# Normed rows turned by one DMA transpose per chunk, with a rearranged start and a shorter last column block

**Profile.** One profiled execution on the slowest core, in us unless ns is written; L12 is line 12 of the kernel. 1 busy time (PEld: TensorE's weight loads), 2 busy tenths in 40 slices (PEclk: granted clock), 3 DMA queues, 4 the chain that ended last, 5 costly groups with the idle time before them and its releaser, 6 DMA issues.

```text
span 635.1 us, 23120 instructions; the slowest of 8 cores (631.2 to 635.1 us)
## 1 busy us (share of the span) xinstructions
PE 599.5 (94%) x9525; PEld 558.0 (88%) x9525; DVE 481.5 (76%) x1533; ACT 376.0 (59%) x1211; POOL 266.6 (42%) x430
## 2 busy tenths in 40 slices
PE   2999999999999899999999999999999999999964
PEld 1798888888878779999999999999999999999533
DVE  5689998888669977677767777767777767777896
ACT  4787888886459964555445544445444445444482
POOL 3579888887835422322222222222222222222291
PEclk9999999999999999999999999999999999999996
DMA  6611011100000000000000000000000000000005
GB/s 166 202 49 35 22 32 34 34 19 1 2 1 2 2 2 3 4 3 3 4 2 4 3 3 4 2 4 2 4 3 2 4 3 4 2 3 4 2 0 152
DMA packets 12396, 13.08 MB, mean 21 GB/s; under 512 B 1656, under 2 KB 11262, under 8 KB 12032
## 3 DMA queue, kind: packets, MB, share of 16 engines
q1 hardware_dynamic: 11232, 11.04, 6.2%
q10 hardware_dynamic: 1056, 0.52, 0.3%
HBM read 9.20 MB, written 2.36 MB: 18 GB/s over the span
## 4 chain that ended last, share of the span: by engine, by line
PE 57%; DVE 4%; issue 1%; ACT 0%; DVEq 0%
PE bank L1395 29%; PE bank L71 28%; DVE w L1546 1%; DVE sums L1574 1%; PE bank L1429 1%; DVE inc L1551 1%; DVE cpair L1492 0%; DVE cpair L1487 0%; DVE inc L1555 0%; ACT gi L1286 0%; DVE hop L1501 0%; DVE sums L1577 0%; DVE hop L1497 0%; DVEq L1589 0%; ACT tc L1294 0%
## 5 line engine op out<-in xcount | busy, mean ns | idle before, releaser
L1395 PE MATMUL bank<-hop,whh 128*128 128x72 f16 x5712 | 205.7, 198 | 1.0 <-DVE hop L1497 0.9
L1395 PEld LDWEIGHTS bank<-hop,whh 128*128 128x128 f16 x5712 | 200.6, 100 | 2.7 <-DVE hop L1497 2.1
L71 PE MATMUL bank<-xr_words,wih 128*128 128x216 f16 (+3 forms) x2016 | 200.8, 252 | 1.8 <-issue 1.0
L71 PEld LDWEIGHTS bank<-xr_words,wih 128*128 128x128 f16 x2016 | 174.8, 97 | 2.5 <-issue 2.4
L1286 ACT ACTIVATE gi<-bank 128x144 f32<-128x144 f32 x240 | 56.7, 288 | 150.4 <-PE bank L1395 149.3
L1487 DVE SCALAR_TENSOR_TENSOR cpair<-gi 128x72 f32<-128x72 f32 x240 | 50.0, 235 | 89.8 <-ACT gi L1286 89.8
L1168 POOL TENSOR_TENSOR hid<-fo,tc 128x72 f32<-128x72 f32 x128 | 48.4, 399 | 149.1 <-ACT tc L1294 149.1
L1492 DVE TENSOR_TENSOR_SCAN cpair<-fo,cpair 128x144 f32<-128x144 f32 x240 | 97.2, 447 | 0.0
L1168 POOL TENSOR_TENSOR warm_h<-fo,tc 128x72 f32<-128x72 f32 x112 | 41.4, 386 | 127.1 <-ACT tc L1294 127.1
L1294 ACT ACTIVATE tc<-cpair 128x72 f32<-128x72 f32 x240 | 64.4, 268 | 30.9 <-DVE cpair L1492 20.9
L1289 ACT ACTIVATE fo<-bank 128x144 f32<-128x144 f32 x240 | 73.4, 306 | 5.7
(11 more groups left out here) (170 smaller groups left out, 753.0 us busy)
## 6 DMA issues: line engine op xcount, KB each, us to landing
xc<-x SPq DMA_DIRECT2D x16, 256.0 KB, 2.8
out<-inc SPq DMA_DIRECT2D x7, 256.0 KB, 3.8
xr_words<-w_ih SPq DMA_DIRECT2D x1, 1024.0 KB
xr_words<-w_hh SPq DMA_DIRECT2D x1, 1024.0 KB, 7.1
wun_both<-w_spline SPq DMA_DIRECT2D x3, 256.0 KB, 5.4
rows<-txt SPq DMA_DIRECT2D x2, 256.0 KB, 7.5
ekT_both<-w_ih SPq DMA_DIRECT2D x1, 512.0 KB
out<-inc ACTq DMA_DIRECT2D x2, 256.0 KB, 4.4
```

The source lines that it names most:

```text
L71: return pe.matmul(gate_view(bank)[:, g, :, segs], wih[:, wp, kc, half * 4 + pair * 2 + g, :], xr[:, xp, kc, l0:l0 + GROUP, k0 + segs.star ...
L1395: last = pe.matmul(gates(s, half, m // 2)[:, m % 2, k, :], whh[:, part[0], kc, half * 4 + m, :], hop[:, par, part[1], kc, :], start=False, ...
```

**Old kernel.**

| what | us |
|---|---|
| time before, median of 3 runs (range) | 638.02 (637.83 to 638.81) |
| the profiled execution's own time | 637.45 |
| its span (slowest core; all cores 631.2 to 635.1) | 635.1 |
| 70 to 90 us of the span, busy: PE / DVE / ACT / POOL | 20.00 / 18.50 / 16.68 / 16.48 |
| granted TensorE clock in that stretch | 1.00 |
| LDWEIGHTS and MATMUL on bank from `un` (L676), 25 to 110 us | 40 matmuls, 6.1 busy |
| copy of `p_uT` to the high part (L498), mean of one | 0.591 |

**Task.**

```python
# tokenizer: x (4, 256, 64, 64) -> 4096 rows of 256 per batch element
base_out = einsum('blc,ec->ble', silu(x_flat), W_base) + b_base
spline = sigmoid(x_flat[..., None] * bases)           # 3 bases per channel
h = base_out + einsum('blk,ek->ble', spline_flat, W_spline) + b_spline
h = concatenate([h, txt], axis=1)                     # 4608 rows
# linear attention on layernorm(h), then rmsnorm
xn = rmsnorm(layernorm(h), g_pre)
q, k, v = split(xn @ w_qkv, 3)                        # 4 heads of 32
q = softmax(q, over features) * SCALE; k = softmax([mem_k, k], over tokens)
out = (k @ v^T)^T @ q                                 # context, then per token
h = h + rmsnorm(out @ w_out + b_out, g_out) + layernorm(h)
# LSTM over 4608 tokens on layernorm(h), then a gated running sum
lstm_out = lstm(layernorm(h))
w = argmax(lstm_out @ W_lin.T + b_lin) * lstm_out
inc = cumsum(w, tokens)
h = h + 2 * lstm_out + (inc - w) * fw_att + (inc[-1] - inc) * bw_att
```

**Change tried.** It has four parts. The first 16 chunks are no longer turned by TensorE: ScalarE copies `un` to an f16 high part in token order, VectorE makes the low part from it, and ScalarE then issues one DMA transpose of both (256 KB) into `unT`, after the first of three groups of spline tanh; the last two chunks stay on TensorE. TensorE's query turns go ahead of the key, query and value products. At the start, the weights are split in fewer steps, another engine scales `wba`, the loads are reordered, the tanh table is loaded early and 16 spare matmuls run first. At the end, the last column block takes two VectorE steps in place of three, reading two terms that ScalarE leaves in PSUM, and 18 spare matmuls run ahead of the turns.

```diff
-        unT = sb("unT", [P, 2, HALVES * CH], F16)
+        unT = sb("unT", [P, TPC, 2, HALVES, P], F16)
+        un16 = sb("un16", [P, TPC, 2, E], F16)
...
+        TURNED = C - 2
...
             def rows_high(c):
-                act.wait_ge(uT_psum, c + 1)
+                if c < TURNED:
+                    act.wait_ge(un_ready, c + 1)
+                    reach(act, uT_in, 16 * c)
+                    act.activation(un16[:, :, 0, :], un[c % 2][:], ACT.Copy).then_inc(uhi_ready, 1)
+                else:
+                    act.wait_ge(uT_psum, c - TURNED + 1)
+                    act.wait_ge(v_psum, c)
+                    act.activation(unT_half(0), p_uT_half(), ACT.Copy).then_inc(uhi_ready, 1)
+
+            def rows_turned(c):
+                act.wait_ge(ulo_ready, c + 1)
                 reach(act, v_psum, c)
-                act.activation(unT[:, 0], p_uT[:], ACT.Copy).then_inc(uhi_ready, 1)
+                act.dma_start_transpose(unT[:].rearrange("p t a h k -> p (t a h) k"),
+                                        un16[:].rearrange("p t a e -> p (t a e)")).then_inc(uT_in, 16)
             def splines(k, c):
+                if c >= 0:
+                    rows_high(c)
                 act.wait_ge(x_in[k % 2], 16 * (k // 2 + 1))
...
                     if n == 0 and c >= 0:
-                        rows_high(c)
+                        rows_turned(c)
...
+            act.activation(first_tanh[:], ones[:, 0:1], ACT.Tanh)
             splines(0, -1)
+            act.wait_ge(wba_in, 16)
+            act.activation(wba[:], wba[:], ACT.Copy, scale=0.5 * W_SCALE).then_inc(wba_ready, 1)
...
+            for _ in range(16):
+                pe.matmul(p_v[:], ones16[:], ones16[:].unsqueeze(1).broadcast_to([P, 4, P]), start=True, stop=True)
             for i in range(C - 1):
                     tokens(k, 0)
-                if i >= 1:
-                    turned_rows(i - 1)
...
                     tokens(k, 1).then_inc(tok_psum, 1)
+                if i >= 2:
+                    turned_queries(i - 2)
                 if i >= 1:
                     keys_queries_values(i - 1)
-                if i >= 2:
-                    turned_queries(i - 2)
...
             def rows_low(c):
                 dve.wait_ge(uhi_ready, c + 1)
-                dve.tensor_tensor(unT[:, 1], p_uT[:], unT[:, 0], ALU.subtract).then_inc(uT_ready, 1)
+                if c < TURNED:
+                    dve.tensor_tensor(un16[:, :, 1, :], un[c % 2][:], un16[:, :, 0, :], ALU.subtract).then_inc(ulo_ready, 1)
+                else:
+                    dve.tensor_tensor(unT_half(1), p_uT_half(), unT_half(0), ALU.subtract).then_inc(uT_ready, 1)
...
                 normed_rows(c)
+                if i != 1:
+                    rows_low(c)
...
                     take(i - CT)
-                rows_low(c)
...
             act.wait_ge(tot_ready, 1)
+            act.activation(p_incs[:], inc[:, cols(N - 1)], ACT.Identity, bias=totb[:, 0:1], scale=fmb[:, 0:1])\
+                .then_inc(last_step, 1)
...
+            spare(18, p_part[0])
             for m, n in enumerate(TURNS):
...
-            dve.scalar_tensor_tensor(sums[:, last], w[(N - 1) % AHEAD][:], nfw[:, 0:1], sums[:, last], ALU.mult, ALU.add)\
+            dve.scalar_tensor_tensor(sums[:, last], w[(N - 1) % AHEAD][:], nfw[:, 0:1], p_twice[:], ALU.mult, ALU.add)\
                 .then_inc(last_step, 1)
-            dve.wait_ge(last_step, 1)
-            dve.scalar_tensor_tensor(sums[:, last], inc[:, last], fmb[:, 0:1], sums[:, last], ALU.mult, ALU.add)\
-                .then_inc(last_step, 1)
-            dve.wait_ge(tot_ready, 1)
             dve.wait_ge(last_step, 2)
-            dve.tensor_scalar(sums[:, last], sums[:, last], totb[:, 0:1], None, ALU.add).then_inc(last_part, 1)
+            dve.tensor_tensor(sums[:, last], p_incs[:], sums[:, last], ALU.add).then_inc(last_part, 1)
```

More of the change, by code:

```diff
@@ L113, in token_phase @@
         gpre = sb("gpre", [P, HALVES])
-        bias_rows = sb("bias_rows", [1, 2, E])
         tok_bias = sb("tok_bias", [P, E])
@@ L124, in token_phase @@
         first_sig = sb("first_sig", [P, 1])
+        first_tanh = sb("first_tanh", [P, 1])
         mem_e = sb("mem_e", [P, MEM])
@@ L186, in token_phase @@
         gate_bias = squares[0:1].rearrange("o t e -> o (t e)")
+        bias_rows = [cw[0:1], cwg[0:1]]
         wlast = ekT_both[:].rearrange("p a t d -> p (a t d)")
@@ L222, in token_phase @@
         uhi_ready = sem("uhi_ready")
+        ulo_ready = sem("ulo_ready")
+        uT_in = sem("uT_in")
         silu_ready = sem("silu_ready")
@@ L309, in by_segment, with unT_half, p_uT_half @@
             return p_w[:].rearrange("p (k l) -> p l k", l=LSEG)
+        TURNED = C - 2
+        def unT_half(part):
+            return unT[:, :, part].rearrange("p t h k -> p h t k")
+        def p_uT_half():
+            return p_uT[:].rearrange("p (h t k) -> p h t k", h=HALVES, t=TPC)
         def slot(c):
@@ L318, in copied, with load_text @@
             return (eT_act if COPIES[n] == "s" else eT_dve), COPIES[:n + 1].count(COPIES[n])
+        def load_text(eng, c):
+            eng.dma_start(rows[:, tiles(c), :], txt[chunk(c - CI), :].rearrange("(t p) d -> p t d", p=P))\
+                .then_inc(txt_in[c - CI], 16)
         block = ctx.enter_context(nc.Block())
@@ L333, in _ @@
                 sp.dma_start(wsp32[:, j], w_spline[:, j]).then_inc(wsp_in[j], 16)
+            sp.dma_start(gpre[:], g_pre).then_inc(wqkv_in, 16)
+            load_text(sp, CI)
             sp.dma_start(wba[:], w_base).then_inc(wba_in, 16)
[L336 to L343, removed]
+            sp.dma_start(wqkv32, w_qkv).then_inc(wqkv_in, 16)
+            for dst, src in ((bias_rows[0], b_spline), (bias_rows[1], b_base)):
                 sp.dma_start(dst, src).then_inc(bias_rows_in, 16)
             load_x(1)
-            load_text(CI + 1)
+            load_text(sp, CI + 1)
             load_x(2)
@@ L352, in _ @@
             sp.dma_start(hh_bias[:], b_hh).then_inc(lstm_in, 16)
-            sp.wait_ge(wqkv_ready, 1)
+            sp.wait_ge(wqkv_ready, HALVES)
             sp.dma_start(gate_bias, b_ih).then_inc(lstm_in, 16)
@@ L423, in _ @@
             pool.wait_ge(consts, 8 + HEADS)
-            pool.wait_ge(wba_in, 16)
-            pool.tensor_scalar(wba[:], wba[:], 0.5 * W_SCALE, None, ALU.mult).then_inc(wba_ready, 1)
-            pool.wait_ge(wba_ready, 1)
             splines_low(0)
@@ L514, in splines @@
                     if n == 0 and c >= 0:
-                        rows_high(c)
+                        rows_turned(c)
+            act.wait_ge(consts, 3)
+            act.activation(first_tanh[:], ones[:, 0:1], ACT.Tanh)
             act.wait_ge(hbase_ready, 1)
             splines(0, -1)
+            act.wait_ge(wba_in, 16)
+            act.activation(wba[:], wba[:], ACT.Copy, scale=0.5 * W_SCALE).then_inc(wba_ready, 1)
             act.wait_ge(gpre_ready, 1)
+            act.wait_ge(wqkv_in, 2 * 16)
             for h in range(HALVES):
-                act.activation(wqkv32[:, h, :], wqkv32[:, h, :], ACT.Copy, scale=gpre[:, h:h + 1]).then_inc(wqkv_step, 1)
-            act.wait_ge(wqkv_step, HALVES)
-            act.activation(wqkv[:, 0], wqkv32, ACT.Copy).then_inc(wqkv_step, 1)
+                act.activation(wqkv[:, 0, h, :], wqkv32[:, h, :], ACT.Copy, scale=gpre[:, h:h + 1]).then_inc(wqkv_step, 1)
             def keys(c):
@@ L560, in _ @@
                     rows_high(i - 1)
+                    rows_turned(i - 1)
             act.wait_ge(kneg_early, 2)
@@ L641, in tokens @@
                 out, tok = p_tok[k % 2][:, chunk(t, E)], chunk(t, P)
-                if t == 0:
+                if t == 0 and k > 0:
                     pe.wait_ge(silu_ready, k + 1)
[L644 to L647, removed]
@@ L648, in tokens, with base @@
-                for j, h, wp, sp in products:
[L649 to L655, removed]
+                def base():
+                    for h in range(HALVES):
+                        mm = pe.matmul(out, slu[k % 2][:, h, tok], wba[:, h, :], start=(h == 0 and k > 0),
+                                       stop=(h == HALVES - 1 and k == 0))
+                    return mm
@@ new lines, in tokens @@
+                if k > 0:
+                    base()
+                if k == 0:
+                    products = [(j, h, wp, sp) for j in SPLINES for wp, sp in PARTS[:2] for h in range(HALVES)]
+                    products += [(j, h, *PARTS[2]) for j in SPLINES for h in range(HALVES)]
+                else:
+                    products = [(j, h, wp, sp) for j in SPLINES[:1] for wp, sp in PARTS for h in range(HALVES)]
+                    products += [(j, h, wp, sp) for wp, sp in PARTS for j in SPLINES[1:] for h in range(HALVES)]
@@ L656, in tokens @@
+                for j, h, wp, sp in products:
+                    n = SPLINES.index(j)
+                    if t == 0 and h == 0 and k == 0:
                         if (wp, sp) == PARTS[0]:
```

(65 more changed lines are left out.)

2 lines of the change are left out of this document (removed).

**Effect.** The kernel now needs 3.1% more time.

The changed kernel takes 657.39 us (median of 4 runs, 656.8 to 659.52), the kernel before 638.21 us on the same chip; the ratio is 1.0306 with a 95% interval of 1.0281 to 1.0330. The profiled execution has a span of 655.2 us on its slowest core and 648.1 us on its fastest. In some executions of any of these kernels the cores of one die are granted a lower TensorE clock and take longer; times are compared without them where that matters.

The account below looks back on a forecast made before the run. The prediction took a loop from norm through the DMA turn and queries to the next norm, 9.6 us a chunk, to bound the front. 638 + 20 (front) - 6 (start and end) = 652 us, range 627 to 684.

Parts of the forecast that it names:

- TensorE would lose its place as the engine that sets the pace: Front: TensorE, without idle time before, stops being the limit; removing its transposes from 16 chunks is worth at most 7 us.
- a loop through norm, high part, low part, turn, products and queries: Front: each chunk's norm waits for the previous chunk's queries; 9.1 us summed, 9.6 us a chunk estimated, 1.3 us more.
- The prediction's sum: Front chunk period: 3.5 us products to normed rows, 2.8 to the issue, 2.8 us for the turn; together 9.1 us.
- the 0.5 on top: Front chunk period: the estimate was put at 9.6 us after a sum of 9.1, a transpose being hardly quicker than a copy.
- The size of the turn: DMA transpose in the front: no row of its own, taken from a plain 256 KB load that needs 2.8 us to land.
- Its hold on ScalarE's queue: Issue of the turn in the front: a store issued by ScalarE holds its queue 0.8 us, with 3.3 us free in 20.
- The start, where 2 to 3 us were expected: Kernel start: the new start should give 2 to 3 us.
- The end, where 3 to 4 were expected: Last block: two short steps of 0.7 us shorten its sum to about 1.5 us; 3 to 4 us reach the end.
- The predicted 20 us of loss in the front: Front: 1.3 us more a chunk, about 20 us over 15 chunks.

**Why the prediction was right in its number and wrong in its chain.**

The measured outcome: 657.4 us against 638.2, 3.1% slower, where 652 us (627 to 684) was predicted. The main cause is the order that the DMA turn brought with it: ScalarE's high copy at the head of its work for a chunk, VectorE's low part right behind the norm, TensorE's query turns ahead of the products. In the changed kernel the chunk period is 9.54 us on average, in the kernel before 8.43. With no product waiting for the DMA but the order kept it stays at 9.48; with the order put back as well it is 8.70, and the time 641.4 us. With the turn and its order put back on TensorE, and the new start and end kept, the kernel takes 633.3 us.

- That TensorE would lose its place as the engine that sets the pace: right. It had no idle time from 70 to 90 us before; after, the key products alone have 20.5 us of waits for the DMA ahead of them. The 0.44 us a chunk that the four transposes had held came back in full only where nothing else was in the way: one period in five is 7.9 us with the old order and no product waiting, against 8.32.
- That a loop through norm, high part, low part, turn, products and queries would set the period at 9.1 to 9.6 us: this is the step that failed. The loop exists, but it is 8.0 us long in the changed kernel (2.17 from norm to issue, 3.09 to the products, 2.75 to the next norm). The prediction's sum had the same 2.75 us at its end (1.5 of matmuls and 1.25 of VectorE), but 3.5 us from norm to issue, as it put the issue behind one tanh of 0.6 us and four of 0.4. The trace has the issue at 85.94, right behind the low part (85.20 + 0.71), while three of these tanh start after it. What held the short periods at 9.05 us is another ring, without the DMA: ScalarE waits with its tanh until the rows are normed (1.64 us idle), GpSimd makes its low parts from these tanh and only then the power that the next norm needs. With no product waiting for the DMA, five chunks still took 46.6 us, as in the changed kernel. That the mean of 9.54 us came so near to the predicted 9.6 is luck: the sum gave 9.1, the 0.5 on top had no term, and the chain was another.
- The predicted loop does bind where something lengthens it or shortens the other ring. With the high copy left behind the first four tanh the period was 9.87 us (3.25 + 3.51 + 3.11) and the time 666.1 us. With GpSimd's power 1.2 us earlier it was 8.71 us (2.67 + 2.92 + 3.12), and 659.6 to 660.1 us. So the transpose costs either way: its latency in the old order, the moved order otherwise.
- The long periods of 10.3 to 10.6 us were not foreseen. In them VectorE's multiply of the queries takes 2.43 us beside a GpSimd operation of 2.35 us, against 0.48. With GpSimd's weight split moved out of the front the two that it had made went to 9.0 and 9.2 us. In the kernel before the same kind of GpSimd work met operations of a few elements (1.55 us for 0.17), and TensorE still had no idle time there.
- The size of the turn: right. A plain load of the same 256 KB landed in 2.9 us, the transpose in 3.1. Its hold on ScalarE's queue was 1.25 us and not 0.8, but it cost the tanh 4.3 us of idle time in all.
- The early turn under the weight loads was not in the sum. The second chunk's transpose landed after 10.0 us on the slowest core, as the 1 MB load of the recurrent weights had been issued 3.9 us before it; its products stood 15.46 us behind the first chunk's, where the kernel before has 8.15. That is 7.3 us of the 19, and it differs by core: the longest landing is 5.1 us on the core with the shortest span, 648.1 us. A run bears the size out: with no product waiting for the DMA the third chunk's products stood at 41.5 to 42.8 us, in the changed kernel at 49.4 on the slowest core and 43.2 on the fastest. That the weight load is what delays the transpose was read from the trace and not tried by moving the load.
- The start, where 2 to 3 us were expected: nothing was won. On the slowest cores the first products came 1.2 us sooner (25.53 to 24.29), but over all eight cores they stand at 24.2 us on average against 24.1 before. With the turn on TensorE it is 22.3 us, so the new start is worth 1.8 us and the first turn's landing takes it back. The end, where 3 to 4 were expected: 1.7 us. The last block's first step went from 4.65 to 0.72 us and the last add came 4.9 us sooner, but the stores then landed later (medians of 4.8 and 7.2 us against 3.8 and 4.4), which took 3.2 us back. That part was sized to the last add and not to the last landing.

The sum by rows of the slowest cores: the sixteen chunks +23.1 us, of which the early turn is 7.3, the chunk behind it 1.4 (at a granted clock of 0.81), and the thirteen periods after it 14.4. By the runs these 14.4 divide roughly so: 0.8 us are the waits for the DMA (9.54 to 9.48; 1.7 if one and the same core is compared, 9.61 to 9.48), 10.1 the moved order (9.48 to 8.70), and 3.5 remain (8.70 to 8.43), net of what TensorE saved. In those 3.5 TensorE waits for low parts, which read SBUF beside GpSimd's work; what the transposes' issues on ScalarE add was not tried apart. The start and the end give 2.9 us back. The predicted 20 us of loss in the front came out as 23 for other reasons than those named, so the number is right in part by luck. How the 10.1 us divide between the three moves (high copy, low part, query turns) was not tried one by one.

**What to carry to other kernels.**

Moving a short TensorE step (0.44 us here) to a DMA buys a latency of 3 us and an order that hides it; before counting the saved time, write down every ring that the new order closes, those through engines that never touch the DMA as well, with its length (here 8.0 us through the DMA and 9.0 us without it). A wait put at the head of an in-order engine's turn holds all that stands behind it, and each engine that feeds on that. When a DMA takes over a step that was on an engine, look at what else is in flight at its first uses.

**What the runs showed of the hardware that was not expected.**

- ScalarE's queue issued a DMA at 85.94 us although three tanh that stand ahead of it in the program started only at 85.99, 86.39 and 86.79 us: this issue did not wait for them, and its 1.25 us ran beside them.
- A VectorE operation with two SBUF operands that started 0.2 to 0.3 us behind a GpSimd operation ended 0.3 to 0.5 us after it: 2.43 us for 0.48 beside one of 2.35 us (multiply of the queries), 2.39 for 0.69 beside one of 2.12 us (low part). The kernel before made the same low part from PSUM in 0.68 us beside a GpSimd operation of 2.35 us (its rows are below). The Trainium skill names this case, a GpSimd operation against a VectorE one with two SBUF inputs (GPSIMD Engine Reference, Specifications); the rows agree.

```profile
58.35 2.35 POOL L451 TENSOR_TENSOR squares<-squares,hh_bias 1x1024 f32<-1x1024 f32 x1
...
58.63 0.68 DVE L894 TENSOR_TENSOR unT<-bank,unT 128x512 f16<-128x512 f32 x1
```

- The norm (one SBUF tensor in, one out) lengthened as well: its two operations took 1.48 us together beside GpSimd's low part, in place of 0.73.
- One 256 KB transpose took 3.0 to 13.3 us to land. The longest were the first or second of the sixteen, at the time of the 1 MB load of the recurrent weights on SyncE's queue (issued 3.9 us before the one of 10.0 us, 1.3 us after the one of 13.3 us); no run moved that load.
